# Rows of B and C spread over the partitions by transfers instead of by matmuls, in a selective scan

## What was changed

For pairs 1 to 3 the rows of B and C (32 rows of 1024 f32 for an image) are copied from PSUM, stored to DRAM by SP, and read back by transfers that ACT issues: each reads one row of 4 KB and writes it to all 128 partitions (512 KB), two buffers for B and two for C. The step-sized tokens (dt times x) are kept in `ps[2]`, one multiplication for each image, and the scan works in `ps[3]`, in place: `input` writes there, `scan` overwrites it, `product` reads it. The order on VectorE becomes scan, product, input of the next step. The split into bf16 parts falls away for these pairs. Pair 0 stays as it was. The order table TURNS is written anew for all engines.

```diff
     def heads(self, j, pe, dve, act, sp):
...
+            if rows_by_dma(j):
+                sp += [("store rows", j, h)]
+                dve += both("step sizes")
+            else:
+                dve += both("split rows") + both("step sizes")
...
-                act += [("decay", j, s)]
+                act += [("load b", j, s), ("decay", j, s), ("load c", j, s)] if rows_by_dma(j) else [("decay", j, s)]
...
+                    if rows_by_dma(j):
+                        dve += [("spread x", j, h)]
...
-                pe += [("b rows", j, s), ("c rows", j, s)]
                 pool += [("sum", j, s)]
-                dve += [("scan", j, s)]
+                dve += [("scan", j, s), ("product", j, s)]
                 if s % N_STATE < N_STATE - 1:
                     dve += [("input", j, s + 1)]
-                dve += [("product", j, s)]
...
+        BROW, CROW = (13, 14), (HS, BCS)
...
+            def store_rows(j, h):
+                sp.wait_ge(*bc_hi.at(j, 2 * h + 2))
+                load(state_rows_dram[h], F[0:2 * N_STATE, DTX[h], :], rows_stored[h])
...
             def soft(j, h, q):
 
-                act.wait_ge(*bc_ok.at(j, 2 * h + q + 1))
+                if rows_by_dma(j):
+                    act.wait_ge(*rows_stored[h].at(j, 16))
+                else:
+                    act.wait_ge(*bc_ok.at(j, 2 * h + q + 1))
...
+            def load_row(j, s, row, to, read, landed):
+
+                h, n = s // N_STATE, s % N_STATE
+                if n == 0:
+                    act.wait_ge(*rows_stored[h].at(j, 16))
+                if s < 2:
+                    if j >= 2:
+                        act.wait_ge(*place(j - 2).out_ok.at(j - 2, 1))
+                    act.wait_ge(*y2_ok.at(j - 1, 2))
+                else:
+                    act.wait_ge(*read.at(j, s - 1))
+                src = state_rows_dram[h, row:row + 1, :].broadcast_to([P, L])
+                act.dma_start(f(to[s % 2]), src).then_inc(*landed[s % 2].up(16))
...
+                if unit == "load b":
+                    load_row(j, m, m % N_STATE, BROW, bin_ok, b_in)
+                if unit == "load c":
+                    load_row(j, m, N_STATE + m % N_STATE, CROW, hc_ok, c_in)
...
+            def spread_x(j, h):
+
+                dve.wait_ge(*dtx_ok.at(j, 2 * h + 2))
+                dve.wait_ge(*bin_ok.at(j, N_STATE * h))
+                if j >= 2 and h == 0:
+                    dve.wait_ge(*place(j - 2).out_ok.at(j - 2, 1))
+                v.tensor_tensor(ps[2][:], f(DT[h]), f(XC[h]), ALU.mult).then_inc(*x_ok.up())
+
             def input_term(j, s):
...
+                if rows_by_dma(j):
+
+                    if n == 0:
+                        dve.wait_ge(*x_ok.at(j, h + 1))
+                    dve.wait_ge(*b_in[s % 2].at(j, 16 * (s // 2 + 1)))
+                    dve.wait_ge(*hc_ok.at(j, s))
+                    v.tensor_tensor(ps[3][:], ps[2][:], f(BROW[s % 2]), ALU.mult).then_inc(*bin_ok.up())
+                    return
...
             def scan(j, s):
                 dve.wait_ge(*dA_ok.at(j, s + 1))
                 dve.wait_ge(*bin_ok.at(j, s + 1))
+                if rows_by_dma(j):
+                    v.tensor_tensor_scan(ps[3][:], f(DA[s % 2]), ps[3][:], 0.0, ALU.mult, ALU.add).then_inc(*scan_ok.up())
+                    return
...
             def product(j, s):
...
+                if rows_by_dma(j):
+                    dve.wait_ge(*c_in[s % 2].at(j, 16 * (s // 2 + 1)))
+                    to = f(Y[h]) if n == 0 else f(HC[n % 2])
+                    v.tensor_tensor(to, ps[3][:], f(CROW[s % 2]), ALU.mult).then_inc(*hc_ok.up())
+                    return
```

More of the change, by code:

```diff
@@ L113, in one_of_each, with rows_by_dma @@
     return [(name, j, 0) for name in names]
+def rows_by_dma(j):
+    return j > 0
 def place_of(j):
@@ L129, in __init__ @@
             self.sampling(j, *(of[e]["A"] for e in ("PE", "DVE", "ACT", "POOL", "SP")))
-            self.heads(j, *(of[e]["H"] for e in ("PE", "DVE", "ACT")))
-            self.scan(j, *(of[e]["B"] for e in ("PE", "DVE", "ACT", "POOL")))
+            self.heads(j, *(of[e]["H"] for e in ("PE", "DVE", "ACT", "SP")))
+            self.scan(j, *(of[e]["B"] for e in ("PE", "DVE", "ACT", "POOL", "SP")))
             self.spectral(j, *(of[e]["C"] for e in ("PE", "DVE", "ACT", "SP")))
@@ L173, in sampling, with heads @@
                 dve += [("add conv", j, m // 4)]
-    def heads(self, j, pe, dve, act):
+    def heads(self, j, pe, dve, act, sp):
         for h in range(2):
@@ L181, in heads, with scan @@
                 act += [("soft", j, q), ("exp ln", j, q)]
-            dve += both("split rows") + both("step sizes")
-    def scan(self, j, pe, dve, act, pool):
+            if rows_by_dma(j):
[3 more added lines that the diff above has]
+                dve += both("split rows") + both("step sizes")
+    def scan(self, j, pe, dve, act, pool, sp):
         for h in range(2):
             for s in range(N_STATE * h, N_STATE * h + N_STATE):
-                act += [("decay", j, s)]
+                act += [("load b", j, s), ("decay", j, s), ("load c", j, s)] if rows_by_dma(j) else [("decay", j, s)]
                 if s % N_STATE == 0:
+                    if rows_by_dma(j):
+                        dve += [("spread x", j, h)]
                     dve += [("input", j, s)]
@@ L253 @@
     "SP": """
-        A9 C2 A3 C14 A2 C7 D A C8 A2 C5 D C28 E D""",
+        A9 C2 A3 H C8 A2 C H C9 H C D A C6 H C A2 C9 D H C6 H C21 E D""",
     "POOL": """
-        A288 B32 A141 B A3 B31 A126 B4 A18 B28""",
+        A288 B32 A123 B A3 B3 A B A2 B A5 B A2 B A4 B A2 B A2 B22 A144 B32""",
     "ACT": """
-        A18 H A2 H7 A H2 B3 A2 B2 A B2 A2 B2 H A B2 A2 B2 A B2 A2 B H8 A H A2 B2 A B A B3 A B3 A2 B2 A B2 A2 B2 H A B A3 C4 A2 C
-        H7 C H A H C A2 C3 B2 C B C2 B C B C4 A C4 A2 C8 H C4 B C4 B A C B C B C2 B C B C B C2 B A B C A3 B C A B H8 C H C B2 C B
@@ L260 @@
[L260 to L263, removed]
@@ L264 @@
-        D A2 D A C A D C D H9 C2 B2 C2 B C B C B C4 A B C2 B A5 B2 C H C5 A2 C2 A2 C3 A2 B C B H5 B H4 C B C3 B C2 B C B C B C2 B
-        C B C B C2 B C2 B C B C B C2 B C B C B C2 B C B C B C2 B C B C3 D C2 D2 C D C D2 C D4 C D2 C2 D C2 D2 C16 D C4 D2 C12 D C4
-        D2 C8 D C4 D2 C8 D2 C8 D2 C2 D2 E3 D2 E4 D E D2 E3 D E D2 E4 D E2 D2 E D E2 D E6 D E D E3 D E4 D E12""",
-    "PE": """
[L268 to L281, removed]
@@ L282 @@
-    "DVE": """
[L283 to L290, removed]
+        A18 H A2 H5 A H4 A2 B4 A B2 A2 B2 H A B2 A2 B2 A B2 A2 B H B H7 A H A2 B2 A B A B3 A B3 A2 B2 A B2 A2 B2 H A B A3 C4 A2 C
@@ new lines @@
+        H5 B H C A H C H2 A2 C B6 C2 B C B2 C3 B2 C B C B C2 A2 C4 A C4 H C4 A2 C2 B2 C2 A2 B2 C B C B3 C B C B2 A2 B C B2 C B3 C
+        B C B5 C2 B A B2 C2 A2 B3 A B A B2 C B2 C3 H5 B H2 C H2 C B6 C B C B2 C B C B3 C B2 C2 B2 C B2 C B2 C B3 C B C B3 C B2 C
+        B3 C B C B3 C B C B4 C B C B2 C B2 C3 D3 C D3 C D3 C D A C D2 C D4 A D2 C A C D A D2 C D C2 D2 C D2 A2 D2 H D2 C2 D2 C2 D3
+        C D3 C2 D3 C D C D A2 D C A D A3 C D C D H9 C3 B5 C B C B C B2 C B A B A B C B C B3 C B2 C B A2 B2 C A2 B2 C B3 H C2 B C B
@@ new lines @@
+        C B3 C2 A2 B A C B2 C B A B2 C B2 C B2 C2 A2 B6 C H5 B H4 A C B2 C B3 C A B2 A B2 A B A B C B3 C3 B C B C B6 C B2 C B2 C
+        B2 C B3 C B2 C B2 C B2 C B3 C B C B3 C B C B3 C6 D3 A C D3 C D4 C2 D2 A2 C D6 C A D3 C D A D2 A C D2 C2 D2 H C D2 A C2 D2
+        A2 C D3 C D A D2 C D3 C2 D A D A D C2 D A C2 D C A2 C D C H C A H A2 H2 C H C A B H2 A2 H2 C2 B6 C B C2 B C B A B2 H B C B
+        C2 B A2 B2 C B5 C B C B3 C B C B3 H B C B3 C B C B2 C B H B2 H B3 C2 B H B2 C H B2 C B H2 C H2 C B3 C B2 C B2 C B2 C B2 C
@@ new lines @@
+        B C B3 C2 B2 C B C B4 C B2 C B2 C B C B4 C B C B3 C B C B3 C B2 C B2 C B2 C B2 C2 D2 C2 D2 C D2 C D2 C D4 C2 D2 C D C10 D
+        C4 D2 C12 D C4 D2 C8 D C4 D2 C8 D2 C8 D2 C4 D2 C5 D2 C E3 D E D E2 D E2 D E D E D E3 D E2 D2 E4 D E2 D E7 D E2 D E4 D E4 D
+        E9""",
+    "PE": """
+        A21 H A3 H5 A B2 H2 A2 B4 A B8 A3 B3 H B A B6 A2 B6 A B8 A3 B3 H2 B H B3 H B2 H3 A B3 A4 B2 A B10 A B7 A2 B6 A B8 A3 B3 H
+        B A B6 A2 B3 C A C3 A3 C H C H3 C H3 C A C A2 C13 A2 C6 A2 C6 H C6 A2 C6 A2 C6 A2 C6 A C2 A C3 A4 C2 A C5 H7 C41 D3 C D7 C
+        D2 A D C D3 C D2 C D3 C D2 A C D3 A C D2 A D5 C2 D3 C D2 A D A D2 A D H D2 C D C D2 C D C2 D2 C D3 C D2 C D3 C D2 C D3 C D
+        C D3 C D A2 D C A D A3 C D A C2 D H4 D3 H D8 H2 D6 C3 D10 C D6 C7 A2 C6 A2 C A2 C A C H C9 A2 C A C A C6 A2 C A C H7 A C4
+        A C A3 C A C37 D3 A C D8 C D2 C D2 A2 D C D2 C D3 C D2 C D3 A D2 C D3 A2 D5 A D2 C D C D2 H D C D2 A C D C D2 A2 D C D2 C
+        D3 C D2 A C D3 C D2 C D3 C D A2 D3 A D C D C2 D A C2 D C3 A2 C D C2 H C D13 A H D20 A2 C A H2 C H C A H C A2 H C8 A C H C4
+        A2 C A C7 H C6 H2 C3 H C H C2 H C H C40 D2 C D2 C D2 C D4 C D2 C D C D2 C D2 C D4 C2 D C11 D C6 D2 C6 D C6 D C6 D C6 D2 C6
```

(82 more changed lines are left out.)

## The computation

```python
def _selective_scan(xc, dt, Bmat, Cmat, A, D):      # xc, dt: (8, 1024, 128)
    def step(h, inp):                               # Bmat, Cmat: (8, 1024, 16)
        dt_t, B_t, C_t, x_t = inp
        dA = jnp.exp(dt_t[..., None] * A)
        dBx = dt_t[..., None] * B_t[:, None, :] * x_t[..., None]
        h = dA * h + dBx
        y = jnp.einsum('bdn,bn->bd', h, C_t)
        return (h, y)
    ...
    return jnp.swapaxes(ys, 0, 1) + xc * D
```

## The kernel as it stood

| what | value |
|---|---|
| time, median of 3 runs | 2053.42 us (2043.91 to 2060.05) |
| profiled execution: its own time | 2049.09 us |
| profiled execution: span | 2047.3 us |
| PE busy | 1715.7 us (84%) |
| DVE busy | 1327.3 us (65%) |
| ACT busy | 663.9 us (32%) |
| POOL busy | 907.4 us (44%) |
| chain that ended last, share of PE | 57% |
| `input` of pairs 1 to 3 (L1465, 96 times) | 1210 ns each |
| `product` (L1482, 128 times) | 1214 ns each |
| DMA moved over the span | 148.44 MB, mean 73 GB/s |

### One profiled run, no edit

The page is one execution under the profiler, slowest core; times in us unless marked ns, Lnnn a source line. Parts: engine busy times, 40 slices in busy tenths (PEclk is TensorE's granted clock), DMA queues, the critical chain, the costliest instruction groups (busy, mean ns, idle before and its releaser), DMA issues.

```text
span 2047.3 us, 17705 instructions
## 1 busy us (share of the span) xinstructions
PE 1715.7 (84%) x6341; PEld 976.7 (48%) x6341; DVE 1327.3 (65%) x1540; ACT 663.9 (32%) x1008; POOL 907.4 (44%) x689
## 2 busy tenths in 40 slices
PE   2035686757999997999999989999999889999997
PEld 1012232223664663556446545645556456665753
DVE  2287889977378984656899956588799620001455
ACT  1113223225234433433243424433343332222430
POOL 4587703776354247876443477655644200000000
PEclk7557787878998998999999998999999989999988
DMA  7454203222331124234211332323212102221000
GB/s 187 111 139 112 85 0 93 95 93 72 93 86 31 47 73 121 80 103 117 83 43 47 88 93 85 94 82 101 67 52 57 31 3 60 62 62 31 1 1 21
DMA packets 175295, 148.44 MB, mean 73 GB/s; under 512 B 138340, under 2 KB 138728, under 8 KB 175208
## 3 DMA queue, kind: packets, MB, share of 16 engines
q1 hardware_dynamic: 147560, 71.78, 13.7%
q0 software_dynamic: 27648, 75.53, 12.4%
HBM read 132.01 MB, written 15.24 MB: 72 GB/s over the span
## 4 chain that ended last, share of the span: by engine, by line
PE 57%; DVE 15%; ACT 4%; issue 3%; DMA 0%; DVEq 0%; ACTq 0%; SPq 0%
PE ps L881 42%; PE ps L1059 9%; PE ps L884 3%; DVE tiles L1473 3%; DVE tiles L1482 2%; PE ps L1103 2%; DVE tiles L1465 2%; DVE slot L1416 1%; DVE slot L1420 1%; ACT tiles L698 1%; DVE tiles L1356 1%; ACT tiles L700 1%; ACT tiles L694 1%; DVE normal L1360 0%; DVE sda L1502 0%
## 5 line engine op out<-in xcount | busy, mean ns | idle before, releaser
L635 POOL DMA_INDIRECT slot<-corners,index x576 | 674.3, 1171 | 375.7 <-issue 168.6
L881 PE MATMUL ps<-toep,tiles 128*128 128x512 f32 (+3 forms) x2048 | 588.2, 436 | 2.8 <-ACT tiles L745 0.7
L881 PEld LDWEIGHTS ps<-toep,tiles 128*128 128x128 f32 x2048 | 368.3, 191 | 229.2 <-issue 132.8
L651 POOL TENSOR_TENSOR tiles<-tiles 128x1024 f32<-128x1024 f32 x90 | 225.0, 2500 | 288.2 <-DVE tiles L1473 284.6
L780 ACT COPY tiles<-ps 128x512 f32<-128x512 f32 x256 | 149.4, 584 | 483.1 <-PE ps L881 483.0
L1059 PE MATMUL ps<-tiles,mring 128*128 128x128 f32 (+2 forms) x1024 | 243.0, 381 | 0.0
L1473 DVE TENSOR_TENSOR_SCAN tiles<-tiles 128x1024 f32<-128x1024 f32 x96 | 221.3, 2305 | 11.9 <-ACT tiles L765 0.5
L765 ACT ACTIVATE tiles<-tiles,negA 128x1024 f32<-128x1024 f32 x128 | 146.5, 1149 | 207.9 <-DVE tiles L1473 191.8
L1059 PEld LDWEIGHTS ps<-tiles,mring 128*128 128x128 f32 x1024 | 166.7, 191 | 75.3 <-issue 65.3
L881 PE MATMUL ps<-tiles,sel 96*128 96x512 bf16 x512 | 146.1, 400 | 52.2 <-DVE tiles L1473 27.6
L1416 DVE TENSOR_TENSOR slot<-slot,cweight 128x2304 f32<-128x2304 f32 x64 | 163.6, 2555 | 36.4 <-DMA slot<-corners,index 36.1
(11 more groups left out here) (233 smaller groups left out, 1873.5 us busy)
## 6 DMA issues: line engine op xcount, KB each, us to landing
toep<-in_phi_pad_dram SPq DMA_DIRECT2D x64, 513.0 KB, 4.0
mring<-mixing SPq DMA_DIRECT2D x128, 128.0 KB, 4.3
slot<-corners,index POOLq DMA_INDIRECT x576, 2.8
corners<-turned SPq DMA_DIRECT2D x128, 64.0 KB, 1.8
corners<-tiles SPq DMA_DIRECT2D x4, 648.0 KB, 5.5
residual<-in_x_dram SPq DMA_DIRECT2D x4, 512.0 KB, 3.5
mixing<-tiles SPq DMA_DIRECT2D x16, 128.0 KB, 3.2
out_dram<-residual SPq DMA_DIRECT2D x4, 512.0 KB, 2.9
```

The lines of the kernel that those rows point to most:

```text
L635: g.indirect_dma_start(out=slots[number % 3][:, k, :, :].rearrange("p a c -> p (a c)"), out_offset=None, in_=tables[h], in_offset=bass.Ind ...
L651: g.tensor_tensor(f(Y[h]), f(Y[h]), f(HC[n % 2]), ALU.add).then_inc(*ysum.up())
L881: return t.matmul(o, w, r, start=start, stop=stop)
```

## Measured

New time over old: 1.014, so slower.

The changed kernel takes 2082.0 us (median of 10 runs, 2070.6 to 2091.4) against 2053.2 us: a ratio of 1.014 with a 95% interval of 1.0112 to 1.0168. It is 29 us slower. Its profiled execution has a span of 2078.1 us, against 2047.3 us.

What follows compares the result with a forecast made beforehand. The prediction took TensorE and VectorE as both nearly full where the scan runs, and TensorE as full in the tail. It summed 2053 - 100 (spreading) + 15 (late transfers) to about 1968 us, range 1915 to 2050.

Steps and rivals of the forecast that it cites:

- tight: Row transfers beside the scan: 5.1 us a step with other traffic, two buffers covering about two steps.
- for late rows and for delayed gathers and tiles: Loss from the added row transfers where the scans run, counted as 15 us.
- rows at half that rate: Rival: row transfers take 8.3 us a step, three pairs end the kernel near 2170 us; slower was given 0.20.
- 100 us, nearly all of it on the path: TensorE beside the scans: removing 384 of 512 spreading matmuls saves 100 us, nearly all of it kernel time.
- VectorE can follow: In the scan of pairs 1 to 3, VectorE's 4.7 us a step fits steps of 6.1 and 5.0 us.
- 0.1 us a step: VectorE's three scan operations, now dependent one by one: 10 us in all, about given back by the dropped splits.
- keeps its length: The tail after the last scan, TensorE full and VectorE idle, only starts earlier or later.

## Looking back

### Why the prediction was wrong

The forecast was 1968 us: 100 us of TensorE's time saved, 15 us lost to late transfers, VectorE able to follow, the end as long as before. The kernel took 2082 us. Two terms failed, and one was put at nothing without a reason.

**The main cause of the slower time is the row traffic, and its way is through the tiles of another stage.** The change reads 100 MB more through the DMA engines, and where the scans run the DMA share rises from 0.19 to between 0.58 and 0.72. The spectral convolution beside the scan loads two tiles a filter through the same engines, with two buffers and little time in hand. Its smaller tile went from 4.3 to 5.5 us to land, and TensorE, which had hardly waited for it, now waits 66 us. With the rows cut to an eighth of their bytes, and all else left in place, the waits fell to 9 us and the time to 2034 us: the bytes that were cut cost 48 us. With the rows whole but a third buffer for the tiles, the waits fell to 5 us and the time to 2052 us: 30 of the 48 are the late tiles. The rest was not settled.

The prediction saw that the transfers were "tight" and counted 15 us "for late rows and for delayed gathers and tiles". The mechanism was named, the size was off by three. I compared the rows' rate with the scan's step, and the rows nearly did keep up: they landed in 5.1 us, and VectorE waited for them 14 us before the input and 5 us before the product. The rival that I named, rows at half that rate, did not come. I did not ask how much time in hand the other users of the DMA engines had. The Trainium skill states in "Trainium Kernel Development and Optimization", section Key Constraints, that transfers issued from the SP, ACT and POOL queues all run on the same 16 DMA engines and interleave. The trace agrees: issuing the rows from ACT did not keep them apart from the tiles that SP issues, whose landing went from 4.3 to 5.5 us.

**The step "100 us, nearly all of it on the path" failed, a little in its size and mostly in its path.** The 100 us were counted from the lengths of the records of the spreading matmuls, which went from 146 to 44 us. These records overlap with their neighbours: four of them take 1.03 us, and the next matmul starts after 0.87 us. Counted from start to start, spreading went from 125 to 38 us, by 87 us.

Of this little reached the kernel's time. With the spreading matmuls cut to 16 columns in the kernel before, and no row traffic at all, spreading took 77 us less and the kernel 14 us only; that kernel keeps the old alternation of TensorE with the scan, so a new order can make more of it. TensorE was 93 to 100% busy in these stretches and VectorE 95 to 97%. The prediction set VectorE's 4.7 us a step against steps of 6.1 and 5.0 us and concluded that "VectorE can follow". But in the second stretch that left 0.3 us a step, where the spreading took 0.9: VectorE would be next. Cutting most of the product's work, 86 us of VectorE's time, from the kernel with the rows cut to an eighth took a further 37 us off, and VectorE's share of the chain that ended last fell from 27% to 9%.

Part of the saving was also paid back by the clock. The other matmuls, the same in all these kernels, took 57 us longer in the changed kernel, and 30 us with the spreading cut to 16 columns in the kernel before, with the mean granted clock at 0.879 and 0.893 instead of 0.903. The clock's records in the traces have two levels, and TensorE was busy at the lower one for 331 us in the changed kernel and 264 us with the spreading cut, from 232 us before. A convolution matmul on 512 columns takes 593 ns at the upper level and 1061 ns at the lower (medians), so 98 us more at the lower level make 43 us of the 57, an estimate from these numbers; the rest is open. That the clock falls because TensorE waits more is how I read it; no run took the clock alone.

VectorE's new order also lengthens its step. The prediction put the cost of making the three operations depend on each other at 0.1 us a step. The timeline of the changed kernel shows a step from input to input:

```profile
1133.79 1.23 DVE L1515 TENSOR_TENSOR ps<-ps,tiles 128x1024 f32<-128x1024 f32 x1
1135.12 2.30 DVE L1526 TENSOR_TENSOR_SCAN ps<-tiles,ps 128x1024 f32<-128x1024 f32 x1
1137.45 1.23 DVE L1540 TENSOR_TENSOR tiles<-ps,tiles 128x1024 f32<-128x1024 f32 x1
...
1138.78 1.23 DVE L1515 TENSOR_TENSOR ps<-ps,tiles 128x1024 f32<-128x1024 f32 x1
```

4.99 us, with gaps of 0.10, 0.03 and 0.10 us. In the kernel before, input and product did not depend on each other and overlapped:

```profile
1505.19 1.20 DVE L1465 TENSOR_TENSOR tiles<-tiles,ps 128x1024 f32<-128x1024 f32 x1
...
1506.30 1.21 DVE L1482 TENSOR_TENSOR tiles<-tiles,ps 128x1024 f32<-128x1024 f32 x1
...
1507.64 2.31 DVE L1473 TENSOR_TENSOR_SCAN tiles<-tiles 128x1024 f32<-128x1024 f32 x1
...
1509.88 1.19 DVE L1465 TENSOR_TENSOR tiles<-tiles,ps 128x1024 f32<-128x1024 f32 x1
```

4.69 us. So the step's floor on VectorE rose by 0.3 us, not 0.1; over 96 steps that would be up to 29 us, an estimate from these two steps. No run took this order alone.

**The missing term is the order at the end.** The prediction said that the tail after the last scan "keeps its length". From the end of the last scan to the end of the kernel it took 460 us instead of 443. With only the order of the units after the last scan put back, that stretch took 444 us and the kernel 2068.1 us, 14 us less. In the new order the granted clock stood at 0.61 for 20 us at the start of the last attention, where the old one has 1.00, with TensorE 98% busy at the low clock and 94% at the high one. The change wrote the order table anew there too; I passed over it.

**The sum.** Of the 29 us, the traffic makes +48 and the end's order +14; that leaves about -33 for the lighter TensorE with its new order up to the last scan, a remainder and not a run. The trace of the kernel with the rows cut to an eighth is near it: its last scan ends at 1565 us, 40 us sooner than the 1605 of the kernel before. With a third tile buffer and the old end together the change, whole, takes 2031.8 us, 21 us less than before. The direction that I forecast was there, in about a quarter of the size (21 of 85 us) and behind two costs that outweighed it.

### What to carry to other kernels

When an engine is 95% busy in a stretch and its neighbour too, taking a fifth off one of them can be worth little by itself: look at the second engine's share before you count the first one's saving as time. Where records overlap, count what goes from start to start, not by the records' lengths. Before you move work to the DMA engines, list who else uses them in that stretch and how much time in hand each transfer has from issue to use; one with a few us in hand becomes the new wait, and an earlier issue (another buffer) mends it. Read a rewritten order wherever it differs, not only where the change has its purpose.

### What the runs showed of the hardware

A busy share hides the clock. In the two tails TensorE was 98% and 94% busy in 20 us, and did 79 matmuls at a clock of 0.61 and 115 at 1.00; the forms of the matmuls differ somewhat between the two windows. TensorE's levels are 1.2 and 2.4 GHz (0.5 and 1.0 in the clock's records), so 0.61 means the lower one for most of these 20 us.

Under the row traffic the small transfers suffered no less than the large ones: in the stretch from 975 to 1200 us `mring` (128 KB) landed in 7.2 us and `toep` (513 KB) in 5.6, against 4.3 and 4.0 from 1000 to 1200 us of the kernel before (each `mring` is issued right behind a `toep` on the same queue). And 32 table writes of 64 KB took 23.9 us to issue instead of 17.7, an earlier batch of them 19.7 instead of 16.9.
